# A graph kernel's node stage cut into chunks of nodes, and ScalarE's transfers issued one at a time

**Trace summary.** How to read it: one execution, slowest core, us unless ns; L and a number is a source line. 1 busy time by engine, 2 the same in 40 slices (tenths; PEclk the granted TensorE clock), 3 DMA queues, 4 the chain that set the end, 5 groups by cost and what they waited for, 6 DMA issues and landing times. The chain is left out here.

```text
span 8924.5 us, 233638 instructions
## 1 busy us (share of the span) xinstructions
PE 6479.8 (73%) x55142; PEld 5299.9 (59%) x55143; DVE 4955.1 (56%) x13861; ACT 2834.7 (32%) x8499; POOL 5094.9 (57%) x7138
## 2 busy tenths in 40 slices
PE   1222225767688878888788878888866666888998
PEld 1111114555477756777577756777455555787998
DVE  6333346867455545555455545555322222998999
ACT  1222203545233333333233333333133333222554
POOL 3777736756366646666366646666067776222554
PEclk8555555555799999999899999999655555999999
DMA  2000004434477757777577757777311000332232
GB/s 63 3 3 3 3 29 133 121 98 120 126 200 200 200 132 206 202 203 199 134 201 202 201 132 203 202 203 199 88 24 7 7 7 6 79 82 59 73 72 60
DMA packets 1320021, 1000.55 MB, mean 112 GB/s; under 512 B 479878, under 2 KB 1224219, under 8 KB 1319000
## 3 DMA queue, kind: packets, MB, share of 16 engines
q1 hardware_dynamic: 942230, 649.30, 26.7%
q0 software_dynamic: 134272, 178.98, 10.4%
q10 hardware_dynamic: 243392, 170.76, 6.6%
HBM read 951.88 MB, written 54.19 MB: 113 GB/s over the span
## 5 line engine op out<-in xcount | busy, mean ns | idle before, releaser
L1480 POOL DMA_INDIRECT qg<-q_tab,qidx x2520 | 2390.0, 948 | 1376.2 <-issue 769.9
L1622 DVE COPY ps<-b 128x384 f32<-128x384 f32 x1120 | 627.9, 561 | 1693.5 <-ACT h L1595 1655.3
L1067 PE MATMUL ps<-rhs_i,ohi 128*128 128x128 f32 (+2 forms) x8640 | 1216.7, 267 | 209.1 <-issue 197.1
L1549 PE MATMUL ps<-ohm,h 128*128 128x128 f32 x6720 | 1034.1, 291 | 380.7 <-DVE ps L1622 371.4
L1067 PEld LDWEIGHTS ps<-rhs_i,ohi 128*128 128x128 f32 (+1 forms) x8640 | 1000.4, 163 | 339.1 <-issue 280.6
L1549 PEld LDWEIGHTS ps<-ohm,h 128*128 128x128 f32 x6720 | 839.3, 192 | 592.0 <-issue 591.7
L1595 ACT ACTIVATE h<-ps 128x384 f32<-128x384 f32 x1120 | 549.2, 490 | 1824.7 <-PE ps L1540 1744.8
L1033 POOL COPY near<-x 128x48 bf16 x2160 | 675.4, 351 | 790.7 <-PE ps L1056 433.8
L1195 POOL DMA_INDIRECT got_m<-y_tab,idx_m x832 | 813.1, 977 | 473.5 <-issue 252.3
L375 POOL DMA_INDIRECT list_by_src<-ring,rpos x808 | 782.9, 969 | 348.9 <-issue 255.0
L1212 PE MATMUL ps<-rhs_m,ohi_m 128*128 x2880 | 668.8, 403 | 413.1 <-ACT rhs_m L1238 387.7
(11 more groups left out here) (443 smaller groups left out, 8613.0 us busy)
## 6 DMA issues: line engine op xcount, KB each, us to landing
pb<-p_tab ACTq DMA_DIRECT2D x1680, 96.0 KB
pb<-p_tab SPq DMA_DIRECT2D x1680, 96.0 KB
places<-place_by_turn SPq DMA_DIRECT2D x560, 192.0 KB
places_i<-place_by_meeting SPq DMA_DIRECT2D x360, 256.0 KB, 3.4
places_i<-place_by_meeting SPq DMA_DIRECT2D x720, 128.0 KB, 3.1
qb<-q_tab SPq DMA_DIRECT2D x840, 64.0 KB
qg<-q_tab,qidx POOLq DMA_INDIRECT x2520
nears<-near_by_turn SPq DMA_DIRECT2D x560, 64.0 KB
```

What stands on the lines that cost most here:

```text
L1067: m = pe.matmul(ps[:, bass.ds(to[j], width)], ohi[:, h, j, :], rhs[:, h, j, 0:width], start=False, stop=True, skip_group_check=True)
L1480: pool.indirect_dma_start(qg[:, h, j, :], None, q_tab, IndirectOffsetOnAxis(ap=qidx[:, h, j:j + 1], axis=0)).then_inc(m_got[h], 16)
L1549: m = pe.matmul(ps[:, bass.ds(to[M3 * (h % 2) + j], P)], h2[:, h % 2, j, :], ohm[:, h % 2, j, :], start=False, stop=True, skip_group_check ...
```

**Starting point.**

- median of 3 executions: 8916.31 us (8913.84 to 8923.95)
- the profiled execution: its time, its span: 8926.24 us, 8924.5 us
- PE busy: 6479.8 us (73%)
- PEld busy: 5299.9 us (59%)
- DVE busy: 4955.1 us (56%)
- ACT busy: 2834.7 us (32%)
- POOL busy: 5094.9 us (57%)

**Task.**

```python
h = h @ emb_w + emb_b
for i in range(4):
    ef = concatenate([h[row], h[col], edge_attr], axis=1)
    ef = silu(ef @ edge_w1[i] + edge_b1[i])
    ef = silu(ef @ edge_w2[i] + edge_b2[i])
    ef = ef * edge_mask
    agg = segment_sum(ef, row, num_segments=n)
    nf = silu(concatenate([h, agg], axis=1) @ node_w1[i] + node_b1[i])
    nf = nf @ node_w2[i] + node_b2[i]
    h = (h + nf) * node_mask
out = (h @ out_w + out_b) * node_mask
```

**Patch.** It has three parts. First, between the edge stages one function, update, replaces the separate blocks: copying out the sums, the two node products and the tables of the next layer run in one block, by chunks of 512 nodes, with the first product of a chunk, the second of the chunk before and the tables of the one before that following each other on TensorE. The residual is one fused operation and one multiplication on VectorE instead of a ScalarE eviction and two VectorE operations. Of the splitting of P into three parts, VectorE keeps the first subtraction, and GpSimd takes the other three operations. Second, the weights of all four layers are loaded once, ahead of the first. Third, in the edge stage ScalarE reads the three addresses ahead of the first silu of an even group, and issues one transfer behind that silu, one ahead of the next (odd) group's first silu, and one behind it.

```diff
--- before.py
+++ after.py
@@ -1570,15 +1570,20 @@
 
...
-                        def fetch(k, h):
-                            q, n = h // 2, k * U3 + h
+                        at = []
+
+                        def find(k, h):
+                            n = k * U3 + h
                             if not here(k, h):
                                 return
                             if here(k, h, U3):
                                 act.wait_ge(m_z1, g0 + n - U3 + 2)
-                            at = address(mybir.EngineType.Activation, at_p[0:1, bass.ds(n + 1, 1), 0:4].rearrange("a g j -> a (g j)"), (NB - 1) * P)
-                            for j in range(M3):
-                                act.dma_start(pb[:, h + 1, j, :], p_tab[bass.ds(at[j], P), :]).then_inc(m_act[q], 16)
+                            at[:] = address(mybir.EngineType.Activation, at_p[0:1, bass.ds(n + 1, 1), 0:4].rearrange("a g j -> a (g j)"), (NB - 1) * P)
+
+                        def fetch(k, h, j):
+                            if not here(k, h):
+                                return
+                            act.dma_start(pb[:, h + 1, j, :], p_tab[bass.ds(at[j], P), :]).then_inc(m_act[h // 2], 16)
 
                         def one(k, h):
                             n = k * U3 + h
@@ -1597,11 +1602,19 @@
                         def step(k, h):
                             if here(k, h, 2):
                                 two(*moved(k, h, -2))
+                            if h % 2 == 0:
+                                find(*moved(k, h, 6))
+                            else:
+                                fetch(*moved(k, h, 5), 1)
                             one(k, h)
                             if h % 2 == 0:
-                                fetch(*moved(k, h, 6))
+                                fetch(*moved(k, h, 6), 0)
+                            else:
+                                fetch(*moved(k, h, 5), 2)
                         for h in (0, 2, 4):
-                            fetch(0, h)
+                            find(0, h)
+                            for j in range(M3):
+                                fetch(0, h, j)
                         turns(act, step, K3, U3)
                         two(K3 - 1, U3 - 2)
                         two(K3 - 1, U3 - 1)
@@ -1665,26 +1678,26 @@
...
-            wpq = sb("wpq", [P, 2, HID], F32, st)
+            wpq = sb("wpq", [P, L, 2, HID], F32, st)
...
-            left = sb("left", [P, 2, HID], F32, st)
-            we = sb("we", [36, HID], F32, st)
-            we_part = sb("we_part", [36, HID], BF16, st)
...
+            grown = sb("grown", [P, 2, 512], F32, st)
+            we = sb("we", [36, L * HID], F32, st)
...
+            ew1, nw1 = a["L1_gnn_edge_w1"], a["L1_gnn_node_w1"]
...
+                  (wout[:, :], a["L1_gnn_out_w"]), (bout[:, :], spread(a["L1_gnn_out_b"], FIN)),
+                  *((wpq[:, l, :, :], ew1[l, 0:2 * HID, :].rearrange("(k i) f -> i k f", k=2)) for l in range(L)),
+                  *((wn1[:, l, :, :], nw1[l].rearrange("(k i) f -> i k f", k=2)) for l in range(L)),
+                  *((we[4 * i:4 * i + 4, :].rearrange("r (l f) -> r l f", l=L), ew1[:, 2 * HID:2 * HID + 4, :].rearrange("l r f -> r l f")) for i in range(9)),
+                  (b1[:, :], a["L1_gnn_edge_b1"].rearrange("l f -> f l")), (w2[:, :, :], a["L1_gnn_edge_w2"].rearrange("l i f -> i l f")),
+                  (b2[:, :, :].rearrange("p l f -> p (l f)"), spread(a["L1_gnn_edge_b2"].rearrange("l f -> (l f)"), L * HID)),
+                  (bn1[:, :], a["L1_gnn_node_b1"].rearrange("l f -> f l")), (wn2[:, :, :], a["L1_gnn_node_w2"].rearrange("l i f -> i l f")),
+                  (bn2[:, :], a["L1_gnn_node_b2"].rearrange("l f -> f l"))])
             turn_block(x, FIN, xT)
-            features([wemb[:, :]], [xT], hT, HID, ACT.Identity, bemb[:, 0:1])
-            for layer in range(L):
-                ew1 = a["L1_gnn_edge_w1"][layer]
-                nw1 = a["L1_gnn_node_w1"][layer]
-                load([(wpq[:, 0, :], ew1[0:HID, :]), (wpq[:, 1, :], ew1[HID:2 * HID, :]), *((we[4 * i:4 * i + 4, :], ew1[2 * HID:2 * HID + 4, :]) for i in range(9)),
...
+            u_sum_v, u_sum_a, u_one, u_mid, u_two, u_new, u_pq, u_hi, u_rest, u_split = (
+                Signal("u_" + n) for n in ("sum_v", "sum_a", "one", "mid", "two", "new", "pq", "hi", "rest", "split"))
...
+            def update(layer):
+
+
+                first, last, nx = layer < 0, layer == L - 1, layer + 1
+                nc_ = len(CH)
+                s_v, s_a = u_sum_v.base(0 if first else 4), u_sum_a.base(0 if first else 3)
...
+                def one_bank(c):
+                    return banks[7 if c % 2 == 0 else 0]
+
+                def two_bank(c):
+                    return banks[1 + c % 2]
+
+                def pq_bank(b):
+                    return banks[3 + b % 4]
+
                 with nc.Block() as block:
+                    @block.tensor
+                    def _(pe):
...
+                        def one(c):
+                            at, n = CH[c]
+                            summed_up(c)
+                            if c >= 2:
+                                pe.wait_ge(u_mid.sem, s_mid + c - 1)
+                            if first:
+                                pe.matmul(one_bank(c)[:, 0:n], wemb[:, :], xT[:, at:at + n], start=True, stop=True).then_inc(u_one.sem, 1)
+                                return
+                            pe.matmul(one_bank(c)[:, 0:n], wn1[:, layer, 0, :], hT[:, at:at + n], start=True, stop=False)
+                            pe.matmul(one_bank(c)[:, 0:n], wn1[:, layer, 1, :], aggT[:, at:at + n], start=False, stop=True).then_inc(u_one.sem, 1)
+
+                        def two(c):
+                            at, n = CH[c]
+                            summed_up(min(c + 1, 2))
+                            pe.wait_ge(u_mid.sem, s_mid + c + 1)
+                            if c >= 2:
+                                pe.wait_ge(u_new.sem, s_new + c - 1)
+                            pe.matmul(two_bank(c)[:, 0:n], wn2[:, layer, :], nT[:, at:at + n], start=True, stop=True).then_inc(u_two.sem, 1)
+
+                        def tables(c):
+                            if first:
+                                pe.wait_ge(u_mid.sem, s_mid + c + 1)
+                            else:
+                                pe.wait_ge(u_new.sem, s_new + c + 1)
+                            for b in chunk_blocks(c):
+                                if b < 4:
+                                    summed_up(3 + b)
+                                else:
+                                    pe.wait_ge(u_rest.sem, s_rest + b - 3)
+                                pe.matmul(pq_bank(b)[:, 0:2 * HID], hT[:, b * P:(b + 1) * P],
+                                          wpq[:, nx, :, :].rearrange("p k f -> p (k f)"), start=True, stop=True).then_inc(u_pq.sem, 1)
+
+                        for c in range(nc_ + 2):
+                            if c < nc_:
+                                one(c)
+                            if not first and 1 <= c <= nc_:
+                                two(c - 1)
+                            if not last and c >= 2:
+                                tables(c - 2)
+
+                    @block.scalar
+                    def _(act):
+                        if not first:
+                            for i in (1, 3, 5):
+                                act.activation(aggT[:, 512 * i:512 * i + 512], banks[i], ACT.Copy).then_inc(u_sum_a.sem, 1)
+
+                        def mid(c):
+                            at, n = CH[c]
...
+                            if first:
+                                act.activation(hT[:, at:at + n], one_bank(c)[:, 0:n], ACT.Identity, bias=bemb[:, 0:1]).then_inc(u_mid.sem, 1)
+                            else:
+                                act.activation(nT[:, at:at + n], one_bank(c)[:, 0:n], ACT.Silu, bias=bn1[:, layer:layer + 1]).then_inc(u_mid.sem, 1)
+
+                        def leave(b):
+                            act.wait_ge(u_pq.sem, s_pq + b + 1)
+                            if pq_n[b % 4] + 32 * (b // 4) > 0:
+                                act.wait_ge(pq_out[b % 4], pq_n[b % 4] + 32 * (b // 4))
+                            act.activation(p_out[:, b % 4, 0, :], pq_bank(b)[:, 0:HID], ACT.Copy)
+                            act.activation(q_out[:, b % 4, :], pq_bank(b)[:, HID:2 * HID], ACT.Copy).then_inc(u_hi.sem, 1)
+
+                        for c in range(nc_ + 2):
+                            if c < nc_:
+                                mid(c)
+                            if not last and c >= 2:
+                                for b in chunk_blocks(c - 2):
+                                    leave(b)
...
+                    @block.vector
+                    def _(dve):
+                        if not first:
+                            for i in (0, 2, 4, 6):
+                                n = min(512, NP - 512 * i)
```

(123 more changed lines are left out.)

**Forecast.** TensorE was taken to bound the edge stage, idling for a loop through ScalarE. Edge stages 240 us plus crossings and ends 75 us make 315 us, so 8916 becomes about 8600 us, 8 times in 10 between 8530 and 8730.

**After the run.** Change in run time: -4.1%.

The changed kernel takes 8553.37 us (median, 8547.59 to 8559.94) against 8916.33 us before: ratio 0.9592, 95% interval 0.9575 to 0.9608, 363 us less. Its profiled execution has a span of 8548.6 us.

What follows compares the result with a forecast made beforehand.

Steps and rivals of the forecast that it cites:

- The edge stage was held by ScalarE's queue: Edge stages: three transfers issued together delay the second silu, VectorE's seed and TensorE's sums; removing this saves 240 us.
- What in the queue held the silu: ScalarE on even groups: three transfers issued in one go, 1.33 us, hold the second silu; TensorE's sums wait 0.62 us.
- The size of the edge stage's gain: Edge stage: 280 groups at about 3.05 us plus some 8 us filling, about 862 us; 60 us less per layer.
- The crossings: Between two edge stages: 80.4 us becomes an estimated 60 us, 20 us saved at each of three.
- the term of 43 us: Between two edge stages: TensorE works 43.04 us, which one pipeline has to keep.
- GpSimd as the pace of the tables: Tables between edge stages: GpSimd's share of the splitting may pace them and take back some gain; no size given.
- The ends of L1: Behind the last layer 10 us saved; ahead of the first about 5, a longer load eating part of the gain.
- The way to the other side: Edge stage: issue or address read delays each first silu 0.5 us, losing 560 us, about 9160 us; slower 0.04.

**Why the prediction was right, and where its steps missed.**

**The edge stage was held by ScalarE's queue: right, and the main cause of the gain.** An edge stage walks 280 groups of three tiles of edges, and ScalarE applies two silus in each; on every even group it also issues three transfers. The prediction said that ScalarE's three transfers in a row delay the second silu of a group, that VectorE's seed (its copy of the bias into PSUM) and TensorE's sums wait behind it, and that removing this gives 240 of 315 us. With ScalarE's part of the change alone the kernel took 8643.0 instead of 8921.08 us, 278 us less; with only that part undone the gain shrank from 363 to 85 us. TensorE's wait for the seed in the first edge stage fell from 86.4 to 18.6 us, and in the other three from 90.8, 100.1 and 93.4 to 4.9, 4.9 and 5.5 us. Why more is left in the first stage stays open.

**What in the queue held the silu: half right.** The prediction took the 1.33 us of the three transfers for the cause. The trace of before has the first transfer 0.66 us behind the start of the first silu, since the three addresses are read in between; reads and transfers together end 2.01 us after that start, while TensorE's product for the second silu ends 1.61 us after it, so that this silu would be due at about 1.71 us, as in the kernel after; it began at 2.11 us. With the reads alone moved ahead of the silu and the burst left whole the kernel took 8685.13 us, 236 us less. With the transfers spread and the reads left in place it took 8641.18 us, as little as with both. The cause is the sum: the spreading alone was enough, and the earlier reads alone gave 85% of the gain. The Trainium skill, page "Perfetto Trace Analysis", section "Per-engine timelines", has a ScalarE instruction handed to a wait queue, after which the sequencer goes on to the next, while a transfer of the hardware kind keeps the sequencer until its descriptors are made. The traces agree: a transfer starts 0.13 us into a silu of 0.58 us, and before the change the second silu starts about 0.1 us after the last of the three transfers ahead of it has ended.

**Not the bytes.** With ScalarE's three transfers made one that brings as many bytes (and, where tiles of a group lie in different blocks, the wrong ones) the kernel took 8656.9 us, 264 us less. A crowding of the transfers by three blocks of P (tables in HBM from which each tile takes a block) fetched at once would have left it at 8921 us. With the address reads alone moved, three different blocks still came at once, and 236 us were gained. The Trainium skill, page "DMA: Bandwidth & Descriptors", section "Issuing engines are not separate DMA queues", says that transfers of all issuing engines share the same 16 DMA engines, and that issuing from several engines saves only the sequencers' time, which it calls usually small beside the transfer itself. No run here tests the first. Here the time that the transfers and their address reads took in ScalarE's queue was worth 278 of 8921 us.

**The size of the edge stage's gain: too small.** The prediction put a group at 3.05 us and the filling of a stage at 8 us, which makes 862 us for 280 groups. The first stage took 867.5 us, with one pause of 10 us near its end. The later three stages took 850.2, 842.2 and 847.8 us, or 3.01 to 3.04 us a group with everything in it, and the four together gained 287 us in the traces and 278 us in the runs' medians, not 240. The pace of 3.02 us that the stage of before showed at its end, where no transfer is issued, was about the pace of the whole stage after.

**The crossings: the step that missed most.** A crossing is what lies between the last sums of an edge stage and the first product of the next. The prediction said that the 43 us that TensorE was busy in a crossing must stay, and so came to 60 us and 20 us saved. The crossings took 51.0 to 52.8 us, 27 us less each. The time in which TensorE does nothing came out nearly as forecast, 18.3 us in the first crossing (51.0 - 32.67) against 17 (60 - 43); the term of 43 us was the wrong one. Those 43 us were not a fixed amount of work. Columns are stretch, length, busy time of TensorE's products, TensorE's weight loads, VectorE, ScalarE and GpSimd with instruction counts, granted clock, DMA share, GB/s. In stretches of the kernel before, from the last sums on:

```profile
3291.60:3303.00 11.40, 8.71 (x14) 3.80 (x15) 2.08 (x4) 3.31 (x6) 0.00 (x0) 0.70 0.00 1
...
3319.50:3329.70 10.20, 0.00 (x0) 0.00 (x1) 0.00 (x0) 0.00 (x0) 0.00 (x0) 0.50 0.20 48
3329.70:3337.00 7.30, 6.60 (x16) 4.07 (x16) 5.08 (x19) 2.78 (x12) 3.70 (x10) 0.68 0.23 69
```

and of the kernel after:

```profile
3229.20:3240.00 10.80, 9.76 (x27) 5.25 (x28) 5.86 (x12) 5.38 (x14) 0.72 (x2) 1.00 0.00 0
3240.00:3250.00 10.00, 10.00 (x32) 5.90 (x31) 4.63 (x11) 4.38 (x16) 8.82 (x26) 1.00 0.40 123
3250.00:3269.20 19.20, 9.77 (x35) 5.20 (x33) 7.29 (x21) 6.91 (x30) 16.12 (x48) 0.90 0.45 138
```

Before, TensorE's granted clock was 0.70 on average behind the copying of the sums and 0.50 during the load of weights, when TensorE did nothing, and 0.68 after it, so part of the products ran at the lower of the two levels, 1.2 GHz (from 3294.2 to 3300.0 us the granted clock was 0.50). After, the first product waits 1.07 us for the first copied chunk instead of 2.71 us for all of them, and the clock stays at 1.00 (2.4 GHz) until TensorE's last table product has ended, at 3263.35 us; over the whole crossing it is 0.85 on average, against 0.77 before. The same pair of passes with 512 columns shows it, first before, then after:

```profile
3294.29 2.05 PE L1287 MATMUL ps<-hidT,wn 128*128 128x512 f32 x2 [2.71 <-PEq L1766]
```

```profile
3230.24 1.13 PE L1766 MATMUL ps<-hidT,wn 128*128 128x512 f32 x2 [1.07 <-DVE aggT L1831]
```

TensorE's busy time in the crossing fell from 43.04 to 32.67 us, 10.4 us less, with the same products (0.6 of the 43.04 us belong to the next stage's first product, which starts at 3371.40 us). The clock is about half of it. The 14 pairs of the first node product took 13.9 us before and add up to 10.9 us after. The first six pairs of the table products took 5.23 us before, and after the first four take 1.89 us:

```profile
3237.22 1.89 PE L1787 MATMUL ps<-wpq,hidT 128*128 128x256 f32 x8
```

Six pairs would take about 2.6 us at that pace, so the two together make some 5.6 us (an estimate from these rows). Most of the rest is no matter of the clock. Before, 17 of the 25 pairs of table products stood alone, nearly all behind a wait of 0.35 us for VectorE, and the profile gives each 0.70 us busy, at a granted clock of 1.00 too (3335 to 3345 us); in a row as above a pair adds 0.43 us. Pauses between products thus raise the busy time in two ways.

With the weights alone loaded once a crossing took 67.5 to 69.2 us, 10.5 us less. That leaves 16 us for the pipeline. How much of them the clock gives back was not run by itself.

**GpSimd as the pace of the tables: right.** The prediction held it possible. GpSimd's three operations of a block follow each other nearly without a gap and repeat every 1.10 us. From the sixteenth block on TensorE waits for VectorE's subtraction, this for ScalarE's copies of the block, these for the store of the block four before it, and the store goes out when GpSimd has finished that block:

```profile
3240.63 0.43 POOL L1871 TENSOR_TENSOR left<-left,p_out 128x128 f32<-128x128 f32 x1
3241.12 0.29 POOL L1872 CAST p_out<-left 128x128 bf16<-128x128 f32 x1
3241.35 0.29 POOL L1870 CAST p_out<-left 128x128 bf16<-128x128 f32 x1
3241.73 0.43 POOL L1871 TENSOR_TENSOR left<-left,p_out 128x128 f32<-128x128 f32 x1
...
3254.71 0.70 PE L1787 MATMUL ps<-wpq,hidT 128*128 128x256 f32 x2 [0.19 <-DVE left L1844]
```

25 blocks at this pace are 27.5 us, from 3239.16 to 3269.15 us with some slower ones, more than half of the crossing. VectorE's chain took 1.05 us a block before, so moving the work to GpSimd gave no faster pace; the tables take less of the crossing because they now run beside the node products. Whether another share of the splitting would be faster was not tried.

**The ends of L1.** 10 us were expected behind the last layer, and 8.7 came. About 5 us were expected ahead of the first, and 0.3 came. The longer load of weights there may have taken what the pipeline gave; no run separates the two.

**The way to the other side** was a first silu delayed by the reads and the transfer now ahead of it. It did not occur: the read and the transfer fall into the time in which the second silu ahead of them executes and ScalarE then idles, and the first silu, as before, starts 0.82 us after ScalarE has gone idle, when TensorE's product is ready.

**What to carry to other kernels.**

An engine that computes and also issues transfers has one queue: add up all that stands between two of its operations, address reads as well as transfers, and compare the sum with the time until the second operation's input is ready. A hold that made TensorE wait about 0.62 us in every other group (86.4 us in 139 waits in the first of four stages) was worth 278 of 8921 us, although ScalarE was busy only 32% of the time. And where a stage has pauses of TensorE in it, its busy time is not a floor for the stage without them: read the granted clock of each stretch first, and look whether its products stand alone or in a row.

**What was unexpected of the hardware.**

Near the end of the first edge stage the gathers of Q become slow, before and after the change. The first view is 40 us in the middle of the first stage of the changed kernel, the second 25 us near its end (queue: packets, MB, share of 16 engines).

```profile
q0 software_dynamic: 965, 1.98, 24.1%
```

```profile
q0 software_dynamic: 449, 0.93, 76.2%
```

A megabyte of gathers takes 0.241 x 40 x 16 / 1.98 = 78 us of one DMA engine in the middle and 0.762 x 25 x 16 / 0.93 = 328 us at the end. Three of SyncE's transfers, 1.37 us to issue otherwise, then take 4.36 us, and TensorE's next first product comes 0.34 us after they are issued, behind 10.0 us in which TensorE stands still:

```profile
3205.41 4.36 SPq L1503 DMA_DIRECT2D pb<-p_tab  x3
3210.11 0.48 PE L1523 MATMUL ps<-eat,we 36*128 36x384 bf16 x1 [10.00 <-issue]
```

Why they are slow there stays open. The last groups hold padding, whose gathers may all ask for one row, but no run tests it. The kernel before has the stretch too: from 3245 to 3275 us its gathers take 70.2% of the DMA engines' time for 1.05 MB, though there TensorE's longest wait is one of 3.5 us for the seed.
